# Graph network kernel: a drawn group every nine groups, batch products placed between drawn tiles, and 64-row edge products in one slot

### Which function is being tuned?

```python
def _mlp2(v, W1, b1, W2, b2):
    h = jax.nn.leaky_relu(v @ W1 + b1, negative_slope=0.1)
    return h @ W2 + b2
# first layer
x_t = _mlp2(x, W1n, b1n, W2n, b2n)
e_t = _mlp2(edge_attr, W1e, b1e, W2e, b2e)          # edge_attr (103125, 32), W1e (32, 64)
msgs = x_t[src] * e_t * dp_scale
out = x + jax.ops.segment_sum(msgs, dst, num_segments=3125) * res_w
y = layernorm(out) * gamma + beta
x = layernorm(x + y)
# second layer
msum = jax.ops.segment_sum(x[src], dst, num_segments=3125)
deg = jax.ops.segment_sum(ones, dst, num_segments=3125)
x = layernorm(x + concatenate([x, msum / maximum(deg, 1)[:, None]], 1) @ W.T + b)
```

### What does the change do?

Groups 15, 24, ... 186 are drawn, 20 instead of 18. A draw's preparation starts 10 groups ahead instead of 11, and VectorE makes 21 of its masks, ScalarE 4 (before 20 and 5). Jobs of `products` go only to steps without a drawn tile, two in a step where there are too few. The hidden layer's two products take 64 rows each, rows 0 to 63 and rows 64 to 127, of a weight tile without zero halves for the other rows, and write two PSUM banks; there is one slot for the group instead of two, so that the wait is for the leaky ReLU of the group just before.

```diff
+    DRAWN = list(range(15, 187, 9))
+    BEFORE_REUSE = {2: 119, 3: 152}
+    TILE_STEPS = {g - 5 + k for g in DRAWN for k in range(TILES)}
     NEAR = []
     for n, (b0, nb) in enumerate(NODE[:-2]):
         wide = 2 if b0 + nb <= 8 else 1
         spans = ...
-        each = 2 if READY[n] + STAGES + len(spans) > GROUPS - 2 else 1
-        NEAR += [(READY[n] + STAGES + c // each, n, d0, d1, h0, b0 + nb) for c, (d0, d1, h0) in enumerate(spans)]
-    DRAWN = list(range(15, 187, 10))
+        until = BEFORE_REUSE.get(n, READY[n + 1] + STAGES - 1 if n + 1 < len(NODE) - 2 else GROUPS - 3)
+        quiet = [g for g in range(READY[n] + STAGES, until + 1) if g not in TILE_STEPS]
+        twice = max(len(spans) - len(quiet), 0)
+        assert twice <= len(quiet)
+        at = sorted(quiet + quiet[:twice])
+        NEAR += [(at[c], n, d0, d1, h0, b0 + nb) for c, (d0, d1, h0) in enumerate(spans)]
...
-    LEAD = 11
-    MASK_PLAN = [(2, 1, 1)] * 2 + [(1, 1, 1)] * 4
+    LEAD = 10
+    MASK_PLAN = [(2, 2, 1)] + [(2, 1, 1)] * 4
     FIRST_ACT = sum(sum(x) for x in MASK_PLAN)
-    ACT_STEP = 10
+    ACT_STEP = 9
...
-        w1e_bd = sb("w1e_bd", [P, 2, P])
+        w1e_bd = sb("w1e_bd", [P, P])
...
-        ps_h = [ps[:, j, 0:2 * P] for j in range(SLOTS)]
+        ps_h = ps[:, 0:2, 0:P]
...
             for q in range(4):
-                sp.dma_start(w1e_bd[q * FE:(q + 1) * FE, q // 2, (q % 2) * HE:(q % 2 + 1) * HE], W1e).then_inc(consts, 16)
+                sp.dma_start(w1e_bd[q * FE:(q + 1) * FE, (q % 2) * HE:(q % 2 + 1) * HE], W1e).then_inc(consts, 16)
...
-                z = ps_h[s].rearrange("p (a e) -> p a e", a=2)
-                nc.scalar.activation(hT[:, s, 0, :, :], z, ACT.Relu, bias=b1e_up[:, 0:1], scale=1.0 - SLOPE)
-                nc.scalar.activation(hT[:, s, 1, :, :], z, ACT.Identity, bias=b1e_lo[:, 0:1],
+                nc.scalar.activation(hT[:, s, 0, :, :], ps_h, ACT.Relu, bias=b1e_up[:, 0:1], scale=1.0 - SLOPE)
+                nc.scalar.activation(hT[:, s, 1, :, :], ps_h, ACT.Identity, bias=b1e_lo[:, 0:1],
                                      scale=SLOPE).then_inc(leaky_done, 1)
...
             def hidden(g, j, turn):
-                sl = j % SLOTS
                 pe.wait_ge(ea_landed[j], 16 * (turn + 1))
 
-                wait_from(pe, leaky_done, g - 1)
+                wait_from(pe, leaky_done, g)
                 for a in range(2):
-                    mm = nc.tensor.matmul(ps_h[sl][:, a * P:(a + 1) * P], w1e_bd[:, a, :], ea[:, j, :], start=True, stop=True)
+                    rows = slice(2 * a * FE, 2 * (a + 1) * FE)
+                    mm = nc.tensor.matmul(ps_h[:, a, :], w1e_bd[rows, :], ea[rows, j, :], start=True, stop=True)
                 mm.then_inc(h_done, 1)
```

More of the change, by code:

```diff
@@ L1119, in link @@
                 dve.wait_ge(chain, links[0])
-            nc.vector.memset(w1e_bd[:, :, :], 0.0)
+            nc.vector.memset(w1e_bd[:, :], 0.0)
             nc.vector.memset(w2e_bd[:, :], 0.0)
```

### What did one profiled run look like?

The page is one execution under the profiler, slowest core; times in us unless marked ns, Lnnn a source line. Parts: engine busy times, 40 slices in busy tenths (PEclk is TensorE's granted clock), DMA queues, the critical chain, the costliest instruction groups (busy, mean ns, idle before and its releaser), DMA issues.

```text
span 985.1 us, 26633 instructions
## 1 busy us (share of the span) xinstructions
PE 887.0 (90%) x8913; PEld 717.6 (73%) x8913; DVE 714.1 (72%) x2510; ACT 377.4 (38%) x937; POOL 708.5 (72%) x747
## 2 busy tenths in 40 slices
PE   6779897979999999989789999979999999998896
PEld 5557685858777778868577878757887778886676
DVE  5775757686867788675877777777768786867765
ACT  3342515243525444251525243434434351522214
POOL 3777777776777777777777777777676777777750
PEclk9699999979999989999999999999999999999898
DMA  6322332322232323323232343232223223222221
GB/s 174 83 71 69 79 76 72 86 65 72 72 79 69 87 66 80 75 73 77 72 84 66 82 118 80 69 81 71 73 66 81 77 69 80 70 72 70 67 53 37
DMA packets 118448, 75.47 MB, mean 77 GB/s; under 512 B 78165, under 2 KB 105941, under 8 KB 118309
## 3 DMA queue, kind: packets, MB, share of 16 engines
q0 software_dynamic: 23488, 48.15, 18.8%
q1 hardware_dynamic: 91333, 24.26, 10.8%
q10 hardware_dynamic: 3488, 1.31, 0.5%
HBM read 69.97 MB, written 2.44 MB: 74 GB/s over the span
## 4 chain that ended last, share of the span: by engine, by line
PE 62%; DVE 13%; issue 9%; POOL 7%; DMA 6%; DVEq 1%; ACT 1%; POOLq 0%; SPq 0%
PE ps L928 16%; PE ps L943 12%; PE ps L1011 11%; POOL xg L606 7%; PE ps L950 7%; PE ps L916 6%; DMA xg<-xt_table,idx 4%; PE ps L994 4%; DVE oh_key L1276 4%; PE ps L924 3%; DVE A L1249 2%; DVE msg L1231 1%; PE ps L874 1%; PE ps L985 1%; ACT fin_sq L751 1%
## 5 line engine op out<-in xcount | busy, mean ns | idle before, releaser
L606 POOL DMA_INDIRECT xg<-xt_table,idx x734 | 702.4, 957 | 245.7 <-issue 210.6
L719 ACT ACTIVATE hT<-ps,cols 128x256 f32<-128x256 f32 x202 | 95.8, 474 | 510.6 <-PE ps L916 509.8
L928 PE MATMUL ps<-w2e_bd,hT 128*128 128x128 f32 x1616 | 245.6, 297 | 0.0
L1276 DVE TENSOR_SCALAR oh_key<-iota_k,keyf 128x500 bf16<-128x500 f16 x808 | 242.6, 362 | 1.4 <-ACT keyf L703 1.2
L928 PEld LDWEIGHTS ps<-w2e_bd,hT 128*128 128x128 f32 x1616 | 205.9, 200 | 26.1 <-issue 2.2
L943 PE MATMUL ps<-oh_key,xg 128*128 128x500 bf16 x736 | 191.0, 382 | 1.0 <-DVE A L1291 1.0
L1291 DVE TENSOR_TENSOR A<-ps,A 128x500 f32 x202 | 137.0, 678 | 58.7 <-PE ps L943 55.9
L1011 PE MATMUL ps<-A 128*128 128x192 bf16 x1800 | 162.1, 247 | 0.0
L1011 PEld LDWEIGHTS ps<-A 128*128 128x128 bf16 x1800 | 151.2, 99 | 13.0 <-issue 1.1
L1231 DVE TENSOR_TENSOR msg<-ps,xg 128x256 f32<-128x256 f32 x184 | 77.2, 419 | 110.4 <-DMA xg<-xt_table,idx 69.1
L950 PE MATMUL ps<-oh_rel,msg 128*65 128x20 f32 x1616 | 126.3, 213 | 28.0 <-DVE msg L1231 27.9
(11 more groups left out here) (113 smaller groups left out, 547.9 us busy)
## 6 DMA issues: line engine op xcount, KB each, us to landing
ea<-ea_t SPq DMA_DIRECT2D x202, 64.0 KB
xg<-xt_table,idx POOLq DMA_INDIRECT x734
A<-src_rows SPq DMA_DIRECT2D x18, 256.0 KB
idx<-src_cols SPq DMA_DIRECT2D x202, 2.0 KB
xt_table<-ident_h ACTq DMA_DIRECT2D x1, 800.0 KB, 10.4
xt_table<-xt_sb SPq DMA_DIRECT2D x6, 128.0 KB, 1.9
A<-A SPq DMA_DIRECT2D x2, 384.0 KB
out<-acc SPq DMA_DIRECT2D x5, 128.0 KB
```

The source lines that it names most:

```text
L606: nc.gpsimd.indirect_dma_start(out=rows[:, j, k, :], out_offset=None, in_=table[:, :], in_offset=bass.IndirectOffsetOnAxis(ap=index[:, j, ...
L719: nc.scalar.activation(hT[:, s, 0, :, :], z, ACT.Relu, bias=b1e_up[:, 0:1], scale=1.0 - SLOPE)
L928: mm = nc.tensor.matmul(ps_e[sl][:, a * P:(a + 1) * P], hT[:, sl, part, a, :], w2e_bd[:, :], start=False, stop=(a == 1 and part == 1))
L1276: nc.vector.tensor_scalar(oh_key[:, sl, k, :], iota_k[:, 0:KEYS], kf[:, KEY, k:k + 1], None, ALU.is_equal)
```

### How fast was the old version?

| | before |
|---|---|
| measured, median of 3 | 985.5 us (984.4 to 990.71) |
| profiled execution's own time | 986.92 us |
| its span | 985.1 us |
| PE busy | 887.0 us (90%) |
| PEld busy | 717.6 us (73%) |
| DVE busy | 714.1 us (72%) |
| ACT busy | 377.4 us (38%) |
| POOL busy | 708.5 us (72%) |
| granted TensorE clock | 0.959 of full |
| chain that ended last | PE 62%, DVE 13%, issue 9%, POOL 7%, DMA 6% |

### Faster or slower?

Run time went up by 1.7%.

| | before | after |
|---|---|---|
| measured, median | 985.91 us (984.4 to 990.71, 4 runs) | 1002.8 us (1002.23 to 1005.51, 4 runs) |
| ratio | | 1.0167, 95% interval 1.0139 to 1.0196 |
| span of the profiled execution | 985.1 us | 1001.4 us |
| PE busy | 887.0 us | 940.0 us |
| DVE busy | 714.1 us | 735.2 us |

A forecast was written before the change was run, and what follows sets the result against it. The prediction took GpSimd's queue to pace the kernel, not TensorE, although TensorE is busy 90%. From 985.5 us it took 10.1 us for 8 gathers and 3 us for stalls, giving 972 us, range 965 to 980.

The forecast's parts named there:

- 45 us of TensorE time saved: Hidden layer's products on TensorE: four take about 0.45 us; overlapping 64-row pairs halve that over 202 groups, 45 us.
- 10.1 us for 8 gathers less: GpSimd's queue: two more drawn groups remove 8 gathers of 957 + 300 ns each, 10.1 us, all on the path.
- 3 us for stalls: GpSimd's waits for late TensorE steps: steps with a tile shrink from 5.1 to about 4.9 us, stalls mostly vanish, 3 us.
- 36 of 40 us: TensorE against GpSimd: nine groups need some 36 us of TensorE against 40 us of gathers.
- The single slot costs nothing: Hidden layer's one slot: its wait is already met by the edge rows issued before it, so no cost.
- VectorE's 60 masks more: VectorE's masks: 21 instead of 20 for a draw, 60 more at 305 ns, 18 us in all, at 72% busy.
- The end behind the last gather: Work behind GpSimd's last gather: 30 us, expected to stay.
- The 200 mask products more: TensorE's drawn tiles: 200 more mask products, 8 tiles of 25 at 2.06 to 2.2 us, about 17 us.
- The way to slower that the prediction named: Draws every nine groups: crowding and VectorE's mask waits hold ring slots, 1 us per 20 draws, 990 us; over 1% slower 0.05.

### Why was the prediction wrong?

**The main cause.** The hidden layer's products on 64 rows made the kernel slower, where the prediction counted them as 45 us of TensorE time saved. Alone, on the kernel before, they took it from 989.3 to 999.0 us (ratio 1.0095, 1.0065 to 1.0125). With them put back to 128 rows and everything else of the change kept, the ratio was 1.0002 (0.9984 to 1.0020). They cost in two ways. First, each step of TensorE became 0.11 us longer (5.21 instead of 5.10 us from start to start with a drawn tile). Second, the granted clock was lower: 0.923 to 0.934 over the runs of that kernel against 0.946 to 0.965 over 33 runs of the kernel before. Together TensorE's busy time rose from 887.0 to 924.7 us with the same products.

**Where the 31 us between forecast and measurement lie.** The forecast was 972 us, the measured time 1002.8. The 64 rows account for about 13 us of it (1002.8 against 989.8 with 128 rows and all else kept, measured in two series of runs). Another 13.6 us are gains that the rest of the change did not bring: 10.1 us for 8 gathers less and 3 us for stalls were taken off, and without the 64 rows the kernel took 989.8 us where the kernel before took 989.3. The last 4 us are the kernel before itself, 985.5 us in its first 3 runs and 989.3 us over 26 later ones. So two steps failed, and the sign of the result hangs on the first.

**The step that failed: "half of 0.45 us times 202 groups is 45 us".** The overlap of two 64-row products was real but read from products of 512 columns, four of them back to back in 1.13 us. Here a pair has 128 columns and stands between 128-row products. The profile after shows that hardly any weights are loaded ahead over such a change: the load of the hidden weights starts with the first hidden product, and that of the sums' weights with the first of the sums, 0.08 us and 0.07 us ahead of the end of the phase before, where before each had started 0.27 us ahead. What the pair saves within itself (four weight loads in 0.30 us instead of 0.53) is lost at its two edges, and 0.11 us more: 202 steps of it are 22 us of TensorE time lost, an estimate, and not 45 us saved. The Trainium skill, TensorEngine Tiling (Array Packing), section Key Properties, says that changing the tiling mode, and not only the tile, drains TensorE; by that rule a pair of short products has to pay two drains, and the trace agrees, with 1.51 us for the stretch from the edge rows' first product to the first of the sums, against 1.45 before, and 0.49 against 0.44 us for the sums.

**The clock had no place in the sum.** The granted clock has two levels, 1.2 and 2.4 GHz. It fell to 1.2 GHz behind waits of TensorE: of 3.07 us in the kernel before (at 211 us of the span), of 3.24 us in the one after (at 353 us), of 1.98 us in the kernel with the 64-row layer alone (at 202 us). All three ended with VectorE's addition of the sums, which stood behind its masks and a node block's layer norm, and not with a gather. At half clock an ordinary step takes about 5.6 us, more than the 5.0 us of four gathers. With 64-row products the clock fell no more often (13 stretches at half clock against 16 before), but it stayed down longer: 10.1 against 5.1 us in the mean, and once some 31 us, from about 202 us on, in the kernel with that layer alone, against 10 us in the same place before. Right after it come the steps with drawn tiles, 5.21 us each, in which nothing can be caught up, and GpSimd then stood for 8.1 us in one wait. The same lengthening of the steps by an added 128-row product, whose result nothing uses, cost only 0.28% (0.05 to 0.52%), with the clock as high as before: the other 6.4 us of the 64-row layer go with the clock. Its half-clock time rose by 50 us against the kernel before, worth some 25 us of TensorE time (an estimate: half of it), while with the added product it was 7 us less. All 9 runs with 64-row products and nothing added had a lower clock than any of the 63 without them.

The Trainium skill, TensorE: Matmul & The Clock Gate, section What's actually happening, says that the gate follows how busy the array has been; that the falls come behind waits agrees with it. As for the later rise, the traces show where it comes: in the four profiles with 64-row products it came 4.4 us (median of 39) behind the end of the last of them, with 128 rows 1.0 us (median of 44) behind the last hidden product. So the short phase that returns in every step goes with a clock that stays down; no run tests this by moving the phase, and by what mechanism it does so stays open. Adding the 128-row product to the 64-row kernels did not get the time back: the clock rose by about 0.006 on the kernel with the 64-row layer alone and by 0.011 on the whole change, and the time by 1.5% and 0.6%.

**The second step that failed: 8 gathers less, "10.1 us, all of it on the path".** Eight gathers did fall away, and the median length of one stayed at 944 to 945 ns. But the new schedule alone, with 128-row products, came out at 1.0015 (0.9991 to 1.0040), no gain. In its profile the remaining 726 gathers had become 10.2 us longer in total, and waits grew by 5.7 us, so that the last gather started 5.9 us later than before. Many of the longer ones lie under VectorE's masks: a gather that ran while a mask was being made took 1008 ns in the mean, one without 953 ns, where before it was 967 and 952 ns; and 90 gathers took over 1 us instead of 49. The size varies: in the other three kernels with the new schedule a gather under a mask took 983 to 990 ns, in the other three with the old one 965 to 966 ns. The masks of a draw are now made in five steps instead of six, 21 of them instead of 20. So a mask alone is not what makes a gather that long; it goes with the new placement of the masks. That the masks slow the gathers is read from the traces and was not tested by a run; nor were the number of draws, the mask plan and the placement of the batch products taken apart. The Trainium skill, GPSIMD Engine Reference, section Specifications, lists GpSimd's SBUF interfaces as shared with VectorE and names contention for some of VectorE's instructions; the trace's 1008 against 953 ns would fit it, but whether the masks are among these instructions no run here shows.

**The stalls were to vanish and grew.** The prediction took TensorE's steps to shrink below four gathers and gave 3 us back. They grew to 5.21 us against 5.0, and in the kernel after GpSimd stood idle 18.1 us more than before beyond the usual gaps, 7.5 us of it marked as waits for TensorE, the longest of them 6.5 us. Slack was reckoned as an average over nine groups at full clock (36 of 40 us); it has to be there in each stretch, at the clock of that stretch. Whether the two parts simply add is not shown: 0.15% for the schedule and 0.95% for the 64 rows stand against 1.67% for both, but that last ratio is to 985.9 us, the median of 4 runs of the kernel before; to its 989.3 us over 26 later runs it would be 1.37%. Over eight kernels the time goes with TensorE's busy time: 20 us more of it cost 0.3%, 38 us 0.95%, 53 us 1.7%, 67 and 69 us 2.4% and 2.2%. The busy time itself grows when the clock is low, so this is no separate cause.

**What held.** The single slot costs nothing (ratio 1.0002 with 128 rows). VectorE's 60 masks more were put at 18 us; its busy time rose by 21.1 us in all. The end behind the last gather was to stay, and took 33.6 instead of 31.0 us from that gather's start. The 200 mask products more were put at 17 us of TensorE; their group took 180.4 instead of 162.1 us. The way to slower that the prediction named was that denser draws crowd each other and VectorE's waits before masks hold up ring slots, 1 us for each of 20 draws. Those 20 us on top of 972 are 992 us, not the 990 stated. The schedule alone did take 991.9 us, so its gain was eaten as that way has it, but not by such waits: VectorE stood idle before its masks for 0.7 us there and 1.6 us in the kernel after, against 1.1 us before. It does not explain why the change is slower than the kernel before; the 64 rows do.

### What carries over to other kernels?

Two small products in separate row groups overlap only with each other. Before moving a short phase (here 0.45 us) to 64 rows, look at whether the weight loads at its two edges run ahead of the products before, since that is what the change of shape takes away; whether it pays where many such products stand together no run here tested; the four of 512 columns back to back in 1.13 us suggest it. Look at the granted clock too: here the short phase, back in every step, went with falls that lasted twice as long. Where an engine runs at 90% and another paces it, do not count slack as an average: take the stretch in which the first one is slower than the pace, at the lower clock too. And a saving in a pacing queue is worth the count times the length only if its members keep their length.

### What did the runs show of the hardware?

- Four 64-row instructions of 128 columns between 128-row products: four weight loads in 0.30 us instead of 0.53, yet the step 0.11 us longer, as loads started 0.07 to 0.08 us instead of 0.27 us ahead of the end of the phase before.
- With 64-row products in 202 short phases the mean granted clock of a run was 0.923 to 0.942 (9 runs), and with a further 128-row product in each step 0.926 to 0.949 (8 runs); with 128 rows, 0.946 to 0.974 (63 runs).
- In the profiles the clock came back later with 64-row products: in the median 4.4 us behind the end of the last of them (39 rises, four kernels), against 1.0 us behind the last hidden product with 128 rows (44 rises, four kernels). Half-clock stretches were no more frequent, but 10.1 us instead of 5.1 us long in the mean (the 64-row layer alone against the kernel before).
- An indirect gather's issue on GpSimd took 1008 ns in the mean beside a VectorE mask instruction (512 columns, int16 to bf16) and 953 ns without one, in the kernel with the new schedule alone; in the kernel before 967 and 952 ns.
- A 128-row product of 256 bf16 columns in each step added 0.10 us to the step; it cost the kernel 0.28% where TensorE had been 90% busy, about 1.5% where it had been 93% busy, and 0.6% on the whole change, 94% busy.
